# Two-layer sparse graph kernel: column-half blocks, with part of layer 2 gathered and summed during layer 1

### What does this kernel compute?

```python
x1 = layernorm(x + 0.9 * (adj @ x) + 0.1 * h)
pos, neg = (adj > 0), (adj < 0)                      # as float
node = concat([pos @ x1, neg @ x1], 1) @ node_weight + node_bias
edge = (adj @ x1) @ edge_weight + edge_bias
out = layernorm(x1 + relu(node) + edge)
```

### What does the change do?

The list of a pair of tiles now has five blocks in place of six: for each tile one block of 128 entries from the first half of the columns and one from the second half, and one block shared by the pair, 64 places to each tile, which takes what either half has beyond 128. A first-half block refers only to `z` rows of tiles 0 to 31. From tile 38 of layer 1 on, two first-half blocks per tile (jobs) are gathered, scaled, summed and added into `partial`, a buffer on chip; the 14 left over of the 64 are gathered after the last part of `adj` has been folded and summed in layer 2. `partial` also takes each tile's own `z`, the biases and `x1`, so the read-back of `z` and the bias matmul are gone; in layer 2 an identity matmul adds `partial`, and ScalarE takes the relu. `z` is stored by pairs of tiles, mostly from ScalarE's queue, the row sums of layer 1 run by pairs, the buffers of signs shrink from eight parts to six, and `x` and `h` come in groups of four tiles instead of eight.

```diff
+    BLOCKS = 5
+    SHARED = 4
...
+
+    FIRST_JOB = TILES // 2 + 6
+    JOBS = 2 * (TILES - 1 - FIRST_JOB)
+    LATE_JOBS = TILES - JOBS
+    SIGNS = 6
+    ZRING = 4
+    RING2 = 6
+    SRING = 24 - LATE_JOBS - RING2
...
+        def blocks_of(t):
+
+            return range(2) if t % 2 == 0 else range(2, BLOCKS)
+
+        def jobs_of(n):
+
+            if FIRST_JOB <= n and 2 * (n - FIRST_JOB) < JOBS:
+                return range(2 * (n - FIRST_JOB), 2 * (n - FIRST_JOB) + 2)
+            return range(0)
+
...
-            def own_z_load(q):
-
-                need(sp, result_ready, QUAD * (q - 3))
-                sp.dma_start(own_z[q // 8][:, q % 8 * QUAD:(q % 8 + 1) * QUAD, :],
-                             z_quads[:, q // 2, q % 2, :, :]).then_inc(own_z_landed[q % 4], 16)
-
-            sp.wait_ge(signed, TILES * PARTS)
-            sp.wait_ge(diag_read, TILES)
-            sp.wait_ge(z_landed, 16 * (TILES // QUAD))
-            for q in range(4):
-                own_z_load(q)
...
-                    own_z_load(q + 4)
                 sp.wait_ge(result_ready, QUAD * (q + 1))
-                sp.dma_start(out_quads[:, q // 2, q % 2, :, :], X1[:, QUAD * q:QUAD * (q + 1), :])\
+                sp.dma_start(out_quads[:, q // 2, q % 2, :, :], partial[:, QUAD * q:QUAD * (q + 1), 0:F])\
                     .then_inc(out_landed, 16)
...
+            def z_gather(to, g, b, rows, landed):
+                gp.indirect_dma_start(
+                    out=to, out_offset=None, in_=z_rows[0:rows, :],
+                    in_offset=bass.IndirectOffsetOnAxis(ap=col[:, g, b:b + 1], axis=0),
+                    bounds_check=rows - 1, oob_is_err=False).then_inc(landed, 16)
+
+            for n in range(TILES):
+                value_gathers(n)
+                row_gathers(n)
+                if n == FIRST_JOB:
+
+                    for v in range(2):
+                        pool.wait_ge(z_landed[v], 16 * (PAIRS // 4))
+                for k in jobs_of(n):
+                    need(pool, first_summed, k - ZRING + 1)
+                    z_gather(z_first[:, k % ZRING, :], k // 2, k % 2 * 2, HW, first_gathered[k % ZRING])
+
+
+            pool.wait_ge(folded, TILES * PARTS)
+            for k in range(LATE_JOBS):
+                t = JOBS + k
+                z_gather(z_late[:, k, :], t // 2, t % 2 * 2, HW, late_gathered[k])
+
+            for v in range(2):
+                pool.wait_ge(z_landed[v], 16 * (PAIRS // 2))
             for t in range(TILES):
-                value_gather(t)
-                row_gather(t)
-
-            def z_gather(to, index, landed):
-                gp.indirect_dma_start(
-                    out=to, out_offset=None, in_=z_rows, in_offset=bass.IndirectOffsetOnAxis(ap=index, axis=0),
-                    bounds_check=N - 1, oob_is_err=False).then_inc(landed, 16)
-
-            pool.wait_ge(z_landed, 16 * (TILES // QUAD))
-            pool.wait_ge(folded, TILES * PARTS)
-            pool.wait_ge(pair_col_ready, TILES // 2)
-            for t in range(TILES):
-                s, k = t % RING2, t // 2 % (RING2 // 2)
-                need(pool, sums2_ready, t - (RING2 - 1))
-                for b in range(2):
-                    z_gather(full_rows[:, s, b, :], col[:, t, b:b + 1], gathered2[s])
+                g, s, w = t // 2, t // 2 % SRING, t % RING2
                 if t % 2 == 0:
-                    need(pool, sums2_ready, t - (RING2 - 2))
-                    z_gather(pair_rows[:, k, :], pair_col[:, t // 2:t // 2 + 1], pair_gathered[k])
+                    need(pool, sums2_ready, 2 * (g - SRING + 1))
+                    z_gather(z_shared[:, s, :], g, SHARED, N, shared_gathered[s])
+                need(pool, sums2_ready, t - RING2 + 1)
+                z_gather(z_full[:, w, :], g, t % 2 * 2 + 1, N, full_gathered[w])
...
+                for hf in range(HALVES):
+                    for k in range(SLOTS1):
+                        z = hf * UP + SLOTS1 - 1 - k
+                        nc.tensor.matmul(packed[v][:, 2 * i + hf, :], place[i][:, z:z + P], entry[i][:, hf, k, :],
+                                         start=(k == 0), stop=(k == SLOTS1 - 1))
+                lo = i * LAST
+                for hf in range(HALVES):
+                    for k in range(SLOTS1):
+                        z = P + SLOTS1 - 1 - k if hf == 0 else UP + DOWN + k
+                        last = nc.tensor.matmul(packed[v][lo:lo + LAST, SHARED, :], place[i][:, z:z + LAST],
+                                                entry[i][:, hf, k, :], start=(hf == 0 and k == 0),
+                                                stop=(hf == 1 and k == SLOTS1 - 1))
                 last.then_inc(packed_ready, 1)
 
...
+            def row_sums(g):
+                v = g % 2
+                need(pe, gathered[v], (g // 2 + 1) * (16 * BLOCKS))
+                need(pe, pick_ready, g + 1)
+                need(pe, var_ready, 2 * g)
+                for i in range(2):
+                    lo, to = i * LAST, acc1[i]
+                    for b in range(2 * i, 2 * i + 2):
+                        nc.tensor.matmul(to, pick[:, b, :], G[v][:, b, :], start=(b == 2 * i), stop=False)
+                    last = nc.tensor.matmul(to, pick[lo:lo + LAST, SHARED, :], G[v][lo:lo + LAST, SHARED, :],
+                                            start=False, stop=True)
                 last.then_inc(acc_ready, 1)
 
...
+            def first_sums(k):
+                need(pe, first_scaled, k + 1)
+                need(pe, first_picked, k + 1)
+                need(pe, first_added, k - 1)
+                nc.tensor.matmul(sums2[k % 2][:, 0:2 * F], pick_first[k % 2][:, :], z_first[:, k % ZRING, :],
+                                 start=True, stop=True).then_inc(first_summed, 1)
...
+                for k in jobs_of(n - 2):
+                    first_sums(k)
...
             def sums_of(t):
-                i, s, k = t % 2, t % RING2, t // 2 % (RING2 // 2)
+                i, g = t % 2, t // 2
+                lo = i * LAST
                 need(pe, sums2_read, t - 1)
-                nc.tensor.matmul(sums2[i][:, 0:2 * F], ones[0:1, :], bias[:, :, :], start=True, stop=False)
+                nc.tensor.matmul(sums2[i][:, 0:2 * F], ident[:, :], partial[:, t, :], start=True, stop=False)
                 need(pe, pick2_ready, t + 1)
                 need(pe, rows_scaled, t + 1)
-                for b in range(2):
-                    nc.tensor.matmul(sums2[i][:, 0:2 * F], pick[i][:, b, :], full_rows[:, s, b, :],
-                                     start=False, stop=False)
-                nc.tensor.matmul(sums2[i][:, 0:2 * F], pick[i][:, 2, :], pair_rows[:, k, :],
+                if t >= JOBS:
+                    nc.tensor.matmul(sums2[i][:, 0:2 * F], pick_late[i], z_late[:, t - JOBS, :], start=False, stop=False)
+                nc.tensor.matmul(sums2[i][:, 0:2 * F], pick_shared[g % 2][lo:lo + LAST, :],
+                                 z_shared[lo:lo + LAST, g % SRING, :], start=False, stop=False)
+                nc.tensor.matmul(sums2[i][:, 0:2 * F], pick_full[i], z_full[:, t % RING2, :],
                                  start=False, stop=True).then_inc(sums2_ready, 1)
 
-
-            pe.wait_ge(place_ready, TILES)
-            pe.wait_ge(z_ready, TILES)
+            pe.wait_ge(own_ready, TILES)
+            pe.wait_ge(first_added, JOBS)
...
+            def z_store(g):
+                need(act, z_ready, 2 * (g + 1))
+                act.dma_start(z_pairs[:, g // 4, g % 4, :, :], zq[g % 2][:, :, :]).then_inc(z_landed[g % 2], 16)
+
+            def first_by_value(k):
+
+                need(act, pick_ready, k // 2 + 1)
+                need(act, first_gathered[k % ZRING], (k // ZRING + 1) * 16)
+                rows = z_first[:, k % ZRING, F:2 * F]
+                nc.scalar.activation(rows, rows, ACT.Copy, scale=vals[:, k // 2, k % 2 * 2:k % 2 * 2 + 1])\
+                    .then_inc(first_scaled, 1)
...
+                for k in jobs_of(n - 1):
+                    first_by_value(k)
 
             def rows_by_value(t):
-                s, k = t % RING2, t // 2 % (RING2 // 2)
-                need(act, gathered2[s], (t // RING2 + 1) * 32)
+                g = t // 2
                 if t % 2 == 0:
-                    need(act, pair_gathered[k], (t // RING2 + 1) * 16)
-                    rows = pair_rows[:, k, F:2 * F]
-                    nc.scalar.activation(rows, rows, ACT.Copy, scale=pair_val[:, t // 2:t // 2 + 1])
-                for b in range(2):
-                    rows = full_rows[:, s, b, F:2 * F]
-                    last = nc.scalar.activation(rows, rows, ACT.Copy, scale=vals[:, t, b:b + 1])
-                last.then_inc(rows_scaled, 1)
+                    need(act, shared_gathered[g % SRING], (g // SRING + 1) * 16)
+                    rows = z_shared[:, g % SRING, F:2 * F]
+                    nc.scalar.activation(rows, rows, ACT.Copy, scale=vals[:, g, SHARED:BLOCKS])
+                b = t % 2 * 2
```

(203 more changed lines are left out.)

429 lines of the change are left out of this document (180 added, 249 removed).

### What does the profiler show before the change?

The page is one execution under the profiler, slowest core; times in us unless marked ns, Lnnn a source line. Parts: engine busy times, 40 slices in busy tenths (PEclk is TensorE's granted clock), DMA queues, the critical chain, the costliest instruction groups (busy, mean ns, idle before and its releaser), DMA issues.

```text
span 979.9 us, 19138 instructions
## 1 busy us (share of the span) xinstructions
PE 762.0 (78%) x6341; PEld 534.4 (55%) x6341; DVE 588.0 (60%) x3059; ACT 623.6 (64%) x738; POOL 561.6 (57%) x572
## 2 busy tenths in 40 slices
PE   2778787888778778778878777687764598899877
PEld 1555565556556556556656555565553355555544
DVE  4456565656556556556555656565655558768775
ACT  4978877778677778777776877777850223333332
POOL 5455654565454545555455555455653777777773
PEclk9988987877788978878877989788975759768786
DMA  9999999999999999999999999999921444444442
GB/s 380 420 409 414 412 413 412 414 415 413 415 412 413 411 415 401 416 412 415 412 409 414 413 413 409 417 404 413 415 83 36 158 150 142 145 141 131 136 127 72
DMA packets 66584, 324.61 MB, mean 331 GB/s; under 512 B 18880, under 2 KB 19307, under 8 KB 33716
## 3 DMA queue, kind: packets, MB, share of 16 engines
q1 hardware_dynamic: 46516, 298.01, 75.0%
q0 software_dynamic: 19968, 25.35, 8.7%
HBM read 319.06 MB, written 12.58 MB: 338 GB/s over the span
## 4 chain that ended last, share of the span: by engine, by line
DMA 59%; PE 14%; issue 8%; POOL 8%; ACT 6%; DVE 5%; SPq 0%; POOLq 0%; ACTq 0%
DMA adj<-in_adj 49%; POOL signs L385 6%; DMA vals<-in_adj,at 6%; ACT signs L598 5%; PE bank L511 4%; PE bank L422 3%; PE bank L507 2%; PE bank L513 2%; DMA signs<-z_rows,col 2%; DMA signs<-z_rows,pair_col 1%; PE bank L448 1%; PE bank L460 1%; DVE bit_of L690 1%; DVE pick L782 1%; POOL vals L365 1%
## 5 line engine op out<-in xcount | busy, mean ns | idle before, releaser
L598 ACT ACTIVATE signs<-adj 128x2048 bf16<-128x2048 f32 x256 | 487.7, 1908 | 153.2 <-DMA adj<-in_adj 148.0
L422 PE MATMUL bank<-signs,bit_of 128*128 128x256 bf16 x2048 | 335.0, 322 | 125.4 <-ACT signs L598 124.8
L365 POOL DMA_INDIRECT vals<-in_adj,at x192 | 194.9, 1015 | 285.5 <-DVE at L772 229.2
L422 PEld LDWEIGHTS bank<-signs,bit_of 128*128 128x128 bf16 x2048 | 223.1, 115 | 222.0 <-ACT signs L598 159.5
L375 POOL DMA_INDIRECT gathered<-in_x,col x192 | 191.5, 998 | 58.5 <-issue 58.5
L385 POOL DMA_INDIRECT signs<-z_rows,col x128 | 128.7, 1005 | 51.1 <-issue 35.1
L511 PE MATMUL bank<-signs,pick 128*128 128x256 f32 x256 | 94.5, 504 | 34.8 <-ACT signs L647 34.8
L448 PEld LDWEIGHTS bank<-entry,place 128*128 128x128 bf16 (+1 forms) x2880 | 87.8, 101 | 30.6 <-DVE place L756 29.0
L448 PE MATMUL bank<-entry,place 128*128 128x3 bf16 (+1 forms) x2880 | 93.3, 167 | 13.7 <-DVE place L756 12.3
L782 DVE TENSOR_SCALAR pick<-row_no,rec,vals 128x128 f32<-128x128 f32 x192 | 54.8, 341 | 73.0 <-DMA vals<-in_adj,at 72.8
L713 DVE MAX8 keys<-bank 128x8 f32<-128x256 f32 x128 | 48.8, 423 | 75.8 <-PE bank L422 75.7
(11 more groups left out here) (117 smaller groups left out, 919.7 us busy)
## 6 DMA issues: line engine op xcount, KB each, us to landing
adj<-in_adj SPq DMA_DIRECT2D x256, 1024.0 KB, 17.9
z_rows<-zq SPq DMA_DIRECT2D x16, 512.0 KB, 19.9
adj<-z_rows SPq DMA_DIRECT2D x16, 512.0 KB, 4.6
xg<-in_x SPq DMA_DIRECT2D x8, 512.0 KB, 12.8
hg<-in_L_gnn_h SPq DMA_DIRECT2D x8, 512.0 KB, 19.9
out<-X SPq DMA_DIRECT2D x16, 256.0 KB, 4.9
vals<-in_adj,at POOLq DMA_INDIRECT x192
gathered<-in_x,col POOLq DMA_INDIRECT x192, 5.8
```

The lines of the kernel that those rows point to most:

```text
L365: gp.indirect_dma_start(out=vals[:, t, b:b + 1], out_offset=None, in_=adj_values, in_offset=bass.IndirectOffsetOnAxis(ap=at[t % 2][:, b:b ...
L422: last = nc.tensor.matmul(words[i][:, hf * WORDS:(hf + 1) * WORDS], bit_of[:, j, :], sg[i][:, c:c + WORDS], start=False, stop=(q == PARTS ...
L598: nc.scalar.activation(sg[i][:, q * PW:(q + 1) * PW], A[i][:, q * PW:(q + 1) * PW], ACT.Sign, scale=LIFT).then_inc(signed, 1)
```

### What were the times without the change?

| what | before |
|---|---|
| time, median of 3 runs (range) | 982.7 us (979.68 to 983.5) |
| profiled execution: its own time / its span | 982.03 us / 979.9 us |
| busy, share of the span: PE / DVE / ACT / POOL | 78% / 60% / 64% / 57% |
| DMA, direct queue: bytes, share of 16 engines | 298.01 MB, 75.0% |
| DMA, indirect queue: bytes, share of 16 engines | 25.35 MB, 8.7% |
| chain that ended last | DMA 59%, PE 14%, issue 8%, POOL 8%, ACT 6%, DVE 5% |
| last part of `adj` landed / `z_rows` landed / end | 718 us / 758 us / 980 us |

### What happened to the run time?

New time over old: 1.0919, so slower.

The changed kernel takes 1071.45 us (median of 4 runs, 1070.37 to 1072.42) against 983.1 us (median of 4, 979.68 to 983.6): an estimated ratio of 1.0919, 95% interval 1.09 to 1.0938 (the two medians divide to 1.090). It is 9% slower.

A forecast was written before the change was run, and what follows sets the result against it. It took the adj stream to bound layer 1, then a tail, then GpSimd's gather issue and TensorE alternating in layer 2. Sum: 982.7 - 60 + 16 + 4 = 943 us, 8 times in 10 within 920 to 968.

The forecast's parts named there:

- +4 us (the tail between the layers): Between layer 1 and layer 2: the tail grows by some 4 us, since the last two tiles now wait for each other.
- the 50 early blocks move up to 6.5 MB inside the saturated stream: 16 us: Layer 1: the early gathers of layer 2 add up to 6.5 MB to the stream of adj, 16 us at 412 GB/s.
- The strongest way to slower: Late layer 1 tiles: extra matmuls, scalings and late adj buffer release cost 75 us, giving about 1000 us; slower had chance 0.09.
- The busy shares of 79% and 76%: Late tiles of layer 1: how busy the engines already were that get two more float32 matmuls and two scalings per tile.
- 2.4 to 2.6 us per tile: Layer 2: expected time per tile, between GpSimd's 1.95 and TensorE's 3.0 us; layer 2 takes about 160 us, saving 60.
- the price at the low clock: Layer 2, TensorE: three matmuls a tile of four, 206 in all, take 3.0 us per tile at the low clock.
- the 0.71 of before: Layer 2: TensorE's mean clock in the kernel before the change, 0.71.
- the 96 gathers at 1.3 us (125 us): Layer 2, GpSimd: gathers left after z has landed, 125 us at 1.3 us each, 1.95 us per tile.
- VectorE was to shed 1.3 of 2.2 us per tile: Layer 2, VectorE: the change takes about 1.3 of its 2.2 us away.

### Why was the prediction wrong?

The prediction was 943 us (920 to 968), faster with a chance of 0.87. The kernel took 1071.45 us, 9% more than before. The main cause is layer 1: its end came 93.5 us later in the profiled executions (last signs of `adj` at 821.5 us instead of 728.0), because the early jobs of layer 2 were placed in the engines' in-order programs so that each tile from 38 on became one serial chain of about 15 us instead of the 11.3 us of the stream. In place of the forecast -60 (layer 2), +16 (layer 1) and +4 us (the tail between the layers), the stages gave -20.5, +93.5 and +15.7 us.

**The step that failed: "the 50 early blocks move up to 6.5 MB inside the saturated stream: 16 us".** It took for granted that the stream stays saturated. In size the term was about right for the jobs as such: with their order mended in both places the last signs came at 758.1 us, and without any early jobs at 742.9 us, so 15 us are left for the jobs; that these are the bytes was not tested apart. What it left out was the waits. Split by runs, of the 93.5 us:
- 14.9 us came without any early jobs (the kernel without them took 984.0 us in all), from the rest of the restructured layer 1. Which part of that was not tried. It is spread over layer 1: in 20 to 340 us the changed kernel moved 404 GB/s and the kernel before 414 (an estimate from these two: 2.4% of some 720 us is 17 us).
- 28.9 us came from TensorE's order. The sums of early blocks stood before the last two folds of the next tile and waited for VectorE's late addition (33.7 us of such waits in 220 us of trace). Moving them behind the folds brought the last signs to 792.6 us and the time to 1034.1 us.
- 34.5 us came from ScalarE's order, which showed only once the first was gone: the scaling stood ahead of the next signs and waited for a transfer of 6.6 us that GpSimd had issued last (53.3 us of such waits in 220 us of trace, 10.6 before the sums were moved). Moving it half a tile later brought the last signs to 758.1 us and the time to 1000.8 us.
- 15.2 us is what is left, the jobs' own price or waits not found.

The two figures for order are in the order in which the edits were made, each from one execution; moving the scaling alone was not tried. How far to trust the split: with the sums moved and the shared block on 128 rows, which leaves layer 1 as with the sums moved alone, ten runs scattered over 16 us, and in one of the longest the last signs came at 805.0 us and not at 792.6. The sum of both, 63.4 us, came again as 62.4 us with all three edits (last signs at 759.1 us). These edits move instructions and change no work, so the load as such is ruled out as the cause of these 63 us. The Trainium skill, TensorE: Matmul & The Clock Gate, in "Architectural detail: the array is 16x 32x32, not 1x 128x128", says that ScalarE's and VectorE's queues are strict first in, first out; the trace agrees: ScalarE's signs sat behind its wait for keys for 70.0 us in all, while it was busy 61% of this stretch (480 to 700 us).

**The strongest way to slower was named but priced at a chance of 0.09.** "25 tiles at 3 us each cost 75 us" through late release of the buffers by in-order queues, is what happened in kind and nearly in size: 78.6 us hung on the jobs, 63.4 us of them on the order, 2.5 us per tile. (Its "about 1000 us" does not follow from its own terms: 943 + 75 is 1018 us.) The busy shares of 79% and 76% that it gave as the danger say nothing of a loop. The loop was there to be walked in the diff: the sum waits for the addition of the jobs before, the addition stands last in VectorE's tile, the folds stand behind the sum.

**Layer 2: "2.4 to 2.6 us per tile", 60 us saved.** It was 3.15 us per tile for the first 50 tiles, and 20.5 us were saved. The prediction knew the price at the low clock (3.0 us, close to 3.15) but assumed a clock between the levels, as the 0.71 of before. It was 0.50, the 1.2 GHz level, for over 150 us on end. The cause is the matmul of the shared block on 64 rows: its weight load and the next one come late, so it and the matmul behind it take 1.15 us each instead of 0.85. With that one matmul on all 128 rows, nothing else changed, the clock went to 1.00, layer 2 took 136.3 us and the kernel 1003.6 us, 68 us less. How the late loads kept the clock down was not isolated. At the high clock GpSimd sets the pace, and the 96 gathers at 1.3 us (125 us) that the prediction counted nearly fill it. VectorE was to shed 1.3 of 2.2 us per tile; by its busy time in 80 us of either kernel it went from about 2.3 to 1.3 us, which changed nothing as it was not the limit.

**The tail, from the last signs until all of `z_rows` has landed: 4 us more expected, 15.7 measured.** Without early jobs it was 39.5 us, 9.8 more than before; the pairing of the last tiles is the likely reason, but this was not tried. The remaining 5.9 us went when the sums moved behind the folds (38.0 us).

**The idea was sound.** With the three edits of order and rows the kernel takes 936.36 us, 4.4% faster than before (ratio 0.956, interval 0.9528 to 0.9592), and close to the 943 us forecast. That closeness is in part luck: against before, its layer 1 ends 31.1 us later, its tail is 9.2 us longer and its layer 2 85.7 us shorter, where the forecast had 16, 4 and 60 us, so errors of both signs cancel.

### What carries over to other kernels?

When work is threaded into a pipeline of in-order engines, write down for each new wait what stands behind it on that engine, and follow the loop until it closes; if a loop, divided by the number of tiles it spans, is longer than the period, it sets the period, whatever the busy shares say. Place the consumer of a slow gather, and anything that waits for another engine's last step, behind the instructions that feed the pipeline. And where TensorE is the limit, look at the clock and at which weight loads are hidden before counting matmuls: here half the rows was not half the cost but more than the whole (1.15 us against 0.85, and the same for the next matmul).

### What did the runs show of the hardware?

- A float32 matmul of 256 columns took 0.85 us at the low clock when it and the one ahead of it used all 128 rows, and 1.15 us when it used 64 rows or followed one that did. The kernel before has the same with its one-row bias matmul: 1.15 us for it, and 2.00 us for the two behind it, 1.15 + 0.85. In the weight loads, after (L556 is the shared block's matmul on 64 rows, L558 the one behind it on 128 rows, L551 the next tile's first, on 128 rows):

```profile
929.60 0.50 PEld L556 LDWEIGHTS bank<-signs,adj 64*128 64x128 f32 x2 [0.65 <-DVE adj L982]
930.75 0.50 PEld L558 LDWEIGHTS bank<-signs,adj 128*128 128x128 f32 x2 [0.65 <-issue]
931.34 0.76 PEld L551 LDWEIGHTS bank<-partial,ident 128*128 128x128 f32 x2
```

  The load of L551 follows at once on that of L558 and runs beside a matmul; the loads of L556 and, behind it, of L558 come after 0.65 us without a load. The Trainium skill, TensorE: Matmul & The Clock Gate, "The mechanism" in Part 3, says that weight loads overlap running matmuls only when the row group differs. Here the loads between matmuls on the same 128 rows did overlap, and those of the 64-row matmul and of the one behind it did not; the measurement decides. No run has two 64-row matmuls on end, so whether the change of rows or the short matmul itself stops the overlap is open.
- A page can show TensorE busy 100% and the clock stay at 1.2 GHz: 80 of 80 us at 0.50 from 920 us on, and 140 of 140 us from 800 us on in the kernel without early jobs. With 128 rows for the shared block it was 1.00 about 3 us after the first matmuls. With 64 rows it rose only once the tiles had a fourth matmul, of 0.85 us: 2 to 6 us after the first of these in each of four kernels, and in the changed kernel the half-row matmul fell from 1.15 to 0.63 us at 1036 us. Four such matmuls a tile are no sure way up, though: the kernel before ran them, 1.15 + 1.15 + 0.85 + 0.85 us, 100% busy at 0.50 from 870 to 890 us. The Trainium skill, in "What's actually happening" of the same page, says that the clock is throttled by default and that activity releases it; the trace agrees as far as the rises after the first matmuls go, but 80 us at a busy share of 100% did not bring a release here.
- Zero rows did not keep the clock down: with half of the shared block's one-hot matrix zero, one of the three matmuls of a tile, the granted clock was 1.00 in 840 to 920 us.
